# A two-layer graph network: GpSimd waits for the last gather of the group in front before it issues a group's first gather

## Chip, cores and metric

One Trainium2 chip, one core. The metric is device microseconds of one launch, median of several runs.

## The reference, cut to what matters

Both layers gather a row per edge, transform it, and sum by destination node. `src` and `dst` hold 106,250 edges (sorted by `dst`), `x` is 6250 x 256, all float32.

```python
# layer 0: gathered row of x, edge row, relu, sum by destination
msg = jax.nn.relu(x[src] + edge_attr)
agg = jax.ops.segment_sum(msg, dst, num_segments=x.shape[0])
...   # two dense products with norms and a GELU, node by node; x = layernorm(x + result)

# layer 1: gathered row, edge row, product, GELU, product, mean by destination
h = node_embeddings[src] + edge_embeddings
h = jax.nn.gelu(h @ W1m + b1m, approximate=False)
messages = h @ W2m + b2m
agg = jax.ops.segment_sum(messages, dst, num_segments=n) / jnp.maximum(deg, 1.0)
...   # two dense products with a GELU, and two layer norms, node by node
```

## The kernel before

The edges are cut into G = 104 groups of 1024, a group into 4 pairs of 128-edge tiles (M = 416 pairs), and the edges are passed over twice, once for each layer. GpSimd does nearly nothing but gather: two indirect DMAs a pair (128 rows of 1 KB each) into one of the 16 slots of `m_all`, from `x` in the first pass and from `y_scratch` (layer 1's node rows already multiplied by `W1m`) in the second. Each slot has its own landing semaphore `m_in`, to which each gather adds 16. GpSimd issues a gather once its slot is free again: in the first pass when TensorE has summed the pair 16 places earlier (`pair_summed`), in the second when VectorE has added it to the product (`added`). So the gathers run up to 16 pairs, four groups, ahead of their use. SyncE streams edge rows (first pass) and transposed edge rows (second) into a ring of 8 slots, and the node stages of each layer are woven between the pairs.

Of the kernel before, what the change touches and what calls it, by code (L numbers as in the profile page):

```python
# [19 lines left out]
PAIRS = TILES // 2  # L20
# [5 lines left out]
ROUND = 16  # L26
# [77 lines left out]
def build(nc, x, xT, src, dst, edge, edgeT, w1T, w2T, w1m, w2mT, w1u, w2u, vt, vr, out):  # L104
# [9 lines left out]
    ROUNDS = R + 1  # L114
# [66 lines left out]
    with ExitStack() as ctx:  # L181
# [6 lines left out]
        def sems(name, n):  # L188
            return [sem(f"{name}{i}") for i in range(n)]
# [142 lines left out]
        e_in, m_in = sems("e_in", ERING), sems("m_in", ROUND)  # L332
# [85 lines left out]
        def tile_of(i, s):  # L418

            return 1 if known(i) and ROUND * i + s == M - PAIRS else 0  # L420
# [137 lines left out]
        @block.gpsimd  # L558
        def _(pool):
            def gather(table, sources, n, first=0):  # L560
                g, j = divmod(n, PAIRS)
                for t in range(first, 2):
                    u = 2 * j + t
                    pool.indirect_dma_start(  # L564
                        out=m_sb[n % ROUND][:, t, :], out_offset=None, in_=table,
                        in_offset=bass.IndirectOffsetOnAxis(ap=sources(g, u), axis=0),
                    ).then_inc(m_in[n % ROUND], 16)

            pool.iota(iota_i[:], pattern=[[1, WIN]], base=0, channel_multiplier=0).then_inc(consts_made, 1)
            pool.iota(place[:], pattern=[[1, 1]], base=0, channel_multiplier=1).then_inc(consts_made, 1)  # L570
            pool.memset(ident[:], 0.0).then_inc(consts_made, 1)
            pool.memset(eps[:], EPS).then_inc(consts_made, 1)
            pool.memset(root[:], -0.5).then_inc(consts_made, 1)
            pool.wait_ge(consts_made, 5)
            pool.affine_select(out=ident[:], in_=ident[:], compare_op=ALU.not_equal, fill=1.0, base=0,
                               pattern=[[-1, P]], channel_multiplier=1).then_inc(consts_made, 1)
            pool.wait_ge(src_first, 16)
            for n in range(2 * PAIRS):
                gather(x, lambda g, u: src_0[:, g, u:u + 1], n)
            pool.wait_ge(lists_made, 2)  # L580
            for n in range(2 * PAIRS, M):
                if n >= ROUND:
                    pool.wait_ge(pair_summed, n - ROUND + 1)
                gather(x, lambda g, u: src_p[:, u, g:g + 1], n)

            def deviation(m, rows, at, n):

                pool.tensor_tensor(m.ve[0:rows, at], m.mv[0:rows, at, 1], eps[0:rows, at], ALU.add).then_inc(eps_added, 1)
                pool.wait_ge(eps_added, n)
                pool.tensor_tensor(m.rs[0:rows, at], m.ve[0:rows, at], root[0:rows, at], ALU.pow).then_inc(rooted, 1)  # L590

            def deviation_x(e, at, steps, n):

                pool.wait_ge(x_dev[e], steps)
                deviation(small_x[e], chunks[R + e][1], slice(at, at + 1), n)

            deviation_x(0, 0, 2, 1)
            deviation_x(1, 0, 2, 2)

            pool.wait_ge(lists_made, 4)  # L600
            pool.wait_ge(pair_summed, M)
            pool.wait_ge(y_out, 16 * C)
            for n in range(M):
                if n == 12:

                    pool.wait_ge(xab_out, 32 * C)
                    pool.wait_ge(a_clear, C)
                if n >= ROUND:
                    pool.wait_ge(added, M + n - ROUND + 1)
                gather(y_dram, lambda g, u: src_u[:, u, g:g + 1], n, tile_of(*divmod(n, ROUND)))  # L610


            rows = CHUNK // BLK
            pool.wait_ge(b_dev, DEV_B * (R - 1) + 2)
            pool.wait_ge(b_o, R - 2)
            deviation(small_n, rows, slice(0, 2 * BLK), 3)
            pool.wait_ge(b_dev, DEV_B * (R - 1) + 5)
            pool.wait_ge(b_o, R - 1)
            deviation(small_n, rows, slice(BLK, 2 * BLK), 4)
            deviation_x(0, 0, 6, 5)  # L620
            deviation_x(0, 1, 9, 6)
            deviation_x(1, 0, 6, 7)
            deviation_x(1, 1, 9, 8)
# [1000 lines left out]
```

## Time and profile before

| what | us |
|---|---|
| median of 3 runs | 2635.34 (2629.53 to 2636.87) |
| the profiled execution | 2639.7, its span 2637.9 |
| PE busy (matmul) | 2056.9 (78%) |
| POOL busy (GpSimd) | 1633.8 (62%) |
| DVE busy (VectorE) | 1457.6 (55%) |
| ACT busy (ScalarE) | 1310.1 (50%) |
| from 100 to 1200 us (first pass): DMA share, granted clock | 0.82, 0.91 |
| from 1300 to 2500 us (second pass): DMA share, granted clock | 0.63, 0.88 |

Busy is the time in which an engine runs instructions other than register, branch, semaphore and DMA-issuing ones. The indirect gathers of GpSimd do count: a gather's time is that of writing its descriptors, not of the transfer. The DMA share is the mean busy share of the 16 DMA engines, and the granted clock is TensorE's, as a part of full speed.

### The profile page before, as it was taken

How to read it: one execution, taken by the hardware profiler on the slowest of the kernel's cores; microseconds unless marked ns; L12 is line 12 of the kernel's file. 1: busy time of each engine (PE TensorE's matmuls, PEld its weight loads, DVE VectorE, ACT ScalarE, POOL GpSimd, SP SyncE). 2: the span in 40 equal slices, each digit the busy share in tenths (PEclk: the TensorE clock that was granted, in tenths of full speed). 3: DMA queues.
4: the chain of work that ended last, by engine and by line, in shares of the span. 5: the costliest groups of instructions: out<-in, count | busy, mean ns of one | idle time of the engine just before them, and what ended most of it. 6: DMA issues, size and time to landing. Idle time of an engine off the chain costs nothing.

```text
span 2637.9 us, 37413 instructions
## 1 busy us (share of the span) xinstructions
PE 2056.9 (78%) x9234; PEld 1657.5 (63%) x9234; DVE 1457.6 (55%) x3208; ACT 1310.1 (50%) x2691; POOL 1633.8 (62%) x1689
## 2 busy tenths in 40 slices
PE   3788878788787887878458788788788778787887
PEld 3566656566565666666346666666666667666666
DVE  4355555554545545455335666666665666666665
ACT  4555555555555555555234454444444444445453
POOL 6666666666666666663466666566666666566650
PEclk8899989999898998989768988898898899889887
DMA  6788888888888888886556666666666566666661
GB/s 214 248 278 268 268 260 263 274 266 268 264 261 274 264 272 261 263 271 215 154 150 180 182 188 189 176 183 182 188 184 180 175 182 190 176 176 188 185 190 45
DMA packets 347352, 566.93 MB, mean 215 GB/s; under 512 B 48104, under 2 KB 213604, under 8 KB 347284
## 3 DMA queue, kind: packets, MB, share of 16 engines
q1 hardware_dynamic: 267098, 347.29, 43.0%
q0 software_dynamic: 79824, 218.08, 26.9%
q10 hardware_dynamic: 362, 0.85, 0.1%
q8 instruction: 18, 0.29, 0.0%
q14 instruction: 50, 0.41, 0.0%
HBM read 499.54 MB, written 66.49 MB: 215 GB/s over the span
## 4 chain that ended last, share of the span: by engine, by line
PE 41%; another core or an unknown queue 18%; issue 16%; DVE 14%; ACT 6%; DVEq 4%; ACTq 1%; POOL 0%; POOLq 0%
PE bank L999 12%; PE bank L1055 9%; PE bank L1024 6%; PE bank L1072 4%; DVE m_lo L1325 3%; PE bank L896 3%; PE bank L969 2%; DVE m_all L1307 2%; DVE sel L1250 2%; ACT m_all L739 2%; DVEq L1269 2%; PE bank L981 2%; PE bank L948 2%; DVE bank L1319 1%
## 5 line engine op out<-in xcount | busy, mean ns | idle before, releaser
L564 POOL DMA_INDIRECT m_all<-y_scratch,src_u x831 | 807.2, 971 | 484.3 <-DVE bank L1319 249.3
L564 POOL DMA_INDIRECT m_all<-in_x,src_p x816 | 802.6, 984 | 396.8 <-issue 218.3
L999 PE MATMUL bank<-m_all,sel 128*128 128x257 f32 x1664 | 494.1, 421 | 142.1 <-ACT m_all L739 84.9
L1055 PE MATMUL bank<-w1m_sb,e_all 128*128 128x256 f32 x2076 | 583.3, 423 | 20.8 <-issue 20.5
L1319 DVE TENSOR_TENSOR bank<-bank,m_all 128x512 f32<-128x512 f32 x416 | 289.7, 696 | 445.0 <-remote 243.7
L999 PEld LDWEIGHTS bank<-m_all,sel 128*128 128x128 f32 x1664 | 326.3, 207 | 253.4 <-issue 160.6
L1072 PE MATMUL bank<-m_lo,sel 128*128 128x256 f32 x831 | 289.1, 367 | 250.6 <-DVE m_lo L1325 177.1
L1055 PEld LDWEIGHTS bank<-w1m_sb,e_all 128*128 128x128 f32 x2076 | 423.0, 216 | 81.1 <-issue 25.8
L1024 PE MATMUL bank<-w1m_sb,ez 128*128 128x256 f32 x1248 | 366.6, 421 | 118.4 <-issue 118.3
L774 ACT ACTIVATE m_hi<-bank 128x512 fp32r<-128x512 f32 x416 | 248.0, 596 | 293.7 <-DVE bank L1319 141.9
L1024 PEld LDWEIGHTS bank<-w1m_sb,ez 128*128 128x128 f32 x1248 | 255.7, 210 | 182.2 <-issue 143.4
L1072 PEld LDWEIGHTS bank<-m_lo,sel 128*128 128x128 f32 x831 | 173.2, 208 | 300.1 <-issue 207.2
L739 ACT ACTIVATE m_all<-m_all 128x512 f32<-128x512 f32 x416 | 261.9, 630 | 190.1 <-DVE m_all L1307 112.3
L1263 DVE TENSOR_TENSOR acc<-acc,bank 128x240 f32 (+1 forms) x208 | 75.1, 361 | 484.0 <-remote 298.9
L1307 DVE TENSOR_TENSOR m_all<-bank,m_all 128x512 f32<-128x512 f32 x416 | 283.0, 687 | 64.9 <-ACT bank L735 38.9
L765 ACT COPY bank<-e_all 128x256 f32<-128x256 f32 x208 | 99.1, 476 | 396.5 <-remote 228.9
L1325 DVE TENSOR_TENSOR m_lo<-bank,m_hi 128x512 fp32r<-128x512 f32 x416 | 284.0, 683 | 16.9 <-ACT bank L775 10.8
L775 ACT ACTIVATE bank<-bank 128x512 f32<-128x512 f32 x416 | 246.4, 592 | 0.0
L735 ACT COPY bank<-e_all 128x512 f32<-128x512 f32 x416 | 242.9, 584 | 0.7 <-issue 0.7
L1072 PE MATMUL bank<-m_hi,sel 128*128 128x256 f32 x831 | 233.9, 301 | 7.4 <-issue 7.1
L749 ACT COPY zc<-bank 128x512 f32<-128x512 f32 x104 | 60.9, 586 | 330.5 <-remote 219.3
L1072 PEld LDWEIGHTS bank<-m_hi,sel 128*128 128x128 f32 x831 | 175.9, 212 | 10.0 <-issue 6.5
(176 smaller groups left out, 2030.9 us busy)
## 6 DMA issues: line engine op xcount, KB each, us to landing
e_all<-in_edge SPq DMA_DIRECT2D x416, 256.0 KB
e_all<-in_edgeT SPq DMA_DIRECT2D x208, 256.0 KB
ez<-in_edgeT SPq DMA_DIRECT2D x104, 384.0 KB
z_scratch<-zc SPq DMA_DIRECT2D x104, 384.0 KB
e_all<-z_scratch SPq DMA_DIRECT2D x104, 256.0 KB
e_all<-in_edgeT SPq DMA_DIRECT2D x104, 128.0 KB
e_all<-z_scratch SPq DMA_DIRECT2D x104, 128.0 KB
m_all<-y_scratch,src_u POOLq DMA_INDIRECT x831
```

The costliest lines, as they stand in the source:

```text
L564: pool.indirect_dma_start(out=m_sb[n % ROUND][:, t, :], out_offset=None, in_=table, in_offset=bass.IndirectOffsetOnAxis(ap=sources(g, u), ...
L735: act.copy(e_bank(s)[:], e_all[:, s % ERING, :]).then_inc(e_moved, 1)
L739: act.activation(m_sb[s], m_sb[s], ACT.Relu).then_inc(act_made, 1)
L774: act.activation(hi, z, ACT.Gelu).then_inc(act_high, 1)
L775: act.activation(z, z, ACT.Gelu).then_inc(act_made, 1)
L999: return pe.matmul(psum[:, 0:D + 1], selection[:, u, :].bitcast(F32), m_all[:, slot, u % 2, 0:D + 1], start=(u == 0), stop=(u == TILES - 1 ...
L1024: pe.matmul(ahead_bank[a // 2][:, a % 2 * D:(a % 2 + 1) * D], ez_sb[q % 2][:, k, a * P:(a + 1) * P], w1m_sb[:, k, :], start=(k == 0), stop ...
L1055: last = pe.matmul(z_bank(s)[:, t * D:(t + 1) * D], eT_sb[s % ERING][:, k, t * P:(t + 1) * P], w1m_sb[:, k, :], start=(k == 0), stop=(k == ...
L1072: last = pe.matmul(bank[q % 2][:, 0:D], sel[q % 2][:, u, :], part[s % ZBANKS][:, t * D:(t + 1) * D], start=(u == 2 * j + tile_of(i, s) and ...
L1307: dve.tensor_tensor(m_sb[s], e_bank(s)[:].rearrange("p (t d) -> p t d", d=D), m_sb[s], ALU.add).then_inc(added, 1)
L1319: dve.tensor_tensor(z if in_place else m, z, m, ALU.add).then_inc(done, 1)
L1325: dve.tensor_tensor(lo, z, hi.bitcast(F32), ALU.subtract).then_inc(act_low, 1)
```

## The change

Ahead of the first gather of each group (`n` a multiple of 4), GpSimd also waits for `m_in` of the pair in front, until both gathers of that pair have landed. In the first pass this holds for groups 2 to 103, in the second for groups 1 to 103. No instruction on another engine changes.

```diff
@@ -578,7 +578,14 @@
             for n in range(2 * PAIRS):
                 gather(x, lambda g, u: src_0[:, g, u:u + 1], n)
             pool.wait_ge(lists_made, 2)
+            def landed(n, again):
+
+                earlier = 2 * 16 * ROUNDS if again else 0
+                pool.wait_ge(m_in[(n - 1) % ROUND], earlier + 2 * 16 * ((n - 1) // ROUND + 1))
+
             for n in range(2 * PAIRS, M):
+                if n % (PAIRS) == 0:
+                    landed(n, False)
                 if n >= ROUND:
                     pool.wait_ge(pair_summed, n - ROUND + 1)
                 gather(x, lambda g, u: src_p[:, u, g:g + 1], n)
@@ -605,6 +612,8 @@
 
                     pool.wait_ge(xab_out, 32 * C)
                     pool.wait_ge(a_clear, C)
+                if n % (PAIRS) == 0 and n:
+                    landed(n, True)
                 if n >= ROUND:
                     pool.wait_ge(added, M + n - ROUND + 1)
                 gather(y_dram, lambda g, u: src_u[:, u, g:g + 1], n, tile_of(*divmod(n, ROUND)))
```

## Rows read from the trace of the kernel before

**Rows 1.** Line 564: duration min/median/max in ns, first and last start in us.

```profile
L564 POOL DMA_INDIRECT m_all<-y_scratch,src_u x831: 943/949/1600, 1278.7 to 2563.1; - x167
L564 POOL DMA_INDIRECT m_all<-in_x,src_p x816: 943/949/1598, 29.4 to 1224.4; - x164
```

**Rows 2.** The page's costliest groups: busy us, mean ns | idle before, releaser.

```profile
L564 POOL DMA_INDIRECT m_all<-y_scratch,src_u x831 | 807.2, 971 | 484.3 <-DVE bank L1319 249.3
L564 POOL DMA_INDIRECT m_all<-in_x,src_p x816 | 802.6, 984 | 396.8 <-issue 218.3
```

**Rows 3.** Timeline where the second pass starts: start us, us, engine, line, [idle before].

```profile
1280.15 0.95 POOL L564 DMA_INDIRECT m_all<-y_scratch,src_u  x1 [0.30 <-issue]
...
1282.66 0.95 POOL L564 DMA_INDIRECT m_all<-y_scratch,src_u  x1 [0.30 <-issue]
...
1284.90 0.70 DVE L1319 TENSOR_TENSOR bank<-bank,m_all 128x512 f32<-128x512 f32 x1 [3.21 <-DMA m_all<-y_scratch,src_u]
...
1289.04 0.70 DVE L1319 TENSOR_TENSOR bank<-bank,m_all 128x512 f32<-128x512 f32 x1 [2.72 <-DMA m_all<-y_scratch,src_u]
```

## The prediction

> In both passes the group's period is set by the PE, VectorE and ScalarE chain; GpSimd runs ahead of it and then waits for a free slot, so its idle time costs nothing today. But it has little to spare. The gathers of the first pass start from 29.4 to 1224.4 us, 102 groups, or 11.7 us a group; those of the second from 1278.7 to 2563.1 us, 104 groups, or 12.35 us [rows 1]. Eight gathers of 0.984 or 0.971 us with seven gaps of 0.30 us fill 9.97 and 9.87 us of that [rows 2, 3]. So only about 1.75 and 2.5 us stay free in a period.
>
> The change removes no work and adds one wait a group for a transfer's landing, right behind the last gather's issue, where nothing hides it. Where VectorE waited for gathers, it started 3.8 us after the pair's last gather was issued to its end (1281.10 to 1284.90 us), and 5.4 us after it the next time (1283.61 to 1289.04 us), with the loads of the second pass's start in the way [rows 3]. Either is more than is free. GpSimd's own chain then sets the period, and the slots ahead don't help, since it is the rate that falls.
>
> I take 4.1 us for the landing in steady state, an estimate near the lower of the two. The first pass goes to 14.1 us a group, 2.35 more over 102 waits, 240 us. The second goes to 14.0 us, 1.6 more over 103 waits, 168 us. The sum is some 410 us, 3045 us in all. The bounds: 3.2 us of landing gives 3045 - 205 x 0.9, about 2860; 5.0 us gives about 3230. I trust the middle of that more.
>
> It would end not slower if a landing in steady state took no longer than the idle time that GpSimd has in a period already, under 1.75 us, the two at the start having been held up by that stage's loads; the time would then stay at 2635 us.
>
> I predict 3045 us, 2900 to 3200, with chances of 0.02 for faster, 0.04 for no change and 0.94 for slower.

## The result and the profile after

| | before | after |
|---|---|---|
| median, us | 2634.47 (2626.09 to 2640.3, 10 runs) | 2770.22 (2757.76 to 2789.95, 10 runs) |
| ratio | | 1.0525, 95% interval 1.0495 to 1.0555 |
| span of the profiled execution | 2637.9 | 2785.9 |
| gathers of the first pass, first to last start | 29.4 to 1224.4 | 29.5 to 1440.2 |
| period of a group there (over 102 groups) | 11.72 | 13.83 |
| gathers of the second pass | 1278.7 to 2563.1 | 1462.6 to 2747.0 |
| period of a group there (over 104 groups) | 12.35 | 12.35 |
| first to last add of gathered rows by VectorE, first pass | 36.5 to 1258.6 (1222.1) | 36.1 to 1443.9 (1407.8) |
| the same, second pass | 1284.9 to 2605.4 (1320.5) | 1468.7 to 2756.1 (1287.3) |

The kernel is 5.3% slower: the first pass lost 186 us by VectorE's adds, and the second gained 33. The periods in the table are first to last start over the number of groups, some 0.03 to 0.05 us less than from one group's start to the next. The gathers of the changed kernel, by line (duration in ns, first and last start in us), then the page's groups (busy us, mean ns of one | idle before, releaser), and the two engines' rows where the second pass starts:

```profile
L564 POOL DMA_INDIRECT m_all<-y_scratch,src_u x831: 943/949/1631, 1462.6 to 2747.0; - x167
L564 POOL DMA_INDIRECT m_all<-in_x,src_p x816: 943/949/1565, 29.5 to 1440.2; - x164
```

```profile
L564 POOL DMA_INDIRECT m_all<-in_x,src_p x816 | 793.2, 972 | 622.0 <-DMA m_all<-in_x,src_p 386.8
L564 POOL DMA_INDIRECT m_all<-y_scratch,src_u x831 | 809.5, 974 | 481.3 <-DMA m_all<-y_scratch,src_u 230.2
...
L1316 DVE TENSOR_TENSOR m_all<-bank,m_all 128x512 f32<-128x512 f32 x416 | 287.3, 691 | 702.5 <-DMA m_all<-in_x,src_p 640.9
```

```profile
1463.98 0.95 POOL L564 DMA_INDIRECT m_all<-y_scratch,src_u  x1 [0.30 <-issue]
...
1468.72 0.70 DVE L1328 TENSOR_TENSOR bank<-bank,m_all 128x512 f32<-128x512 f32 x1 [3.19 <-DMA m_all<-y_scratch,src_u]
...
1471.51 0.95 POOL L564 DMA_INDIRECT m_all<-y_scratch,src_u  x1 [0.30 <-issue]
...
1475.23 0.95 POOL L564 DMA_INDIRECT m_all<-y_scratch,src_u  x1 [2.77 <-DMA m_all<-y_scratch,src_u]
```

The first two rows answer to [rows 1]: the first pass grew by 216 us on GpSimd, the second not at all. The next answer to [rows 2]. In the first pass GpSimd's idle time went from 396.8 to 622.0 us, and the wait for a landing ended 386.8 us of it; in the second it stayed (484.3 and 481.3 us), only that a landing ends most of it where VectorE did before. VectorE, which had not waited for a gather in the first pass, now waits 640.9 us for them. The last rows answer to [rows 3]. VectorE again starts 3.8 us after the first pair's last gather was issued (1464.93 to 1468.72), but GpSimd's own wait at the next boundary took 2.77 us.

The waits of the changed kernel show how long a landing took, counted from the end of the last gather's issue (us in total, times, longest):

```profile
POOL m_all L564 <- DMA m_all<-in_x,src_p: 386.8, 96, 6.5
POOL m_all L564 <- DMA m_all<-y_scratch,src_u: 230.2, 92, 4.3
```

That is 386.8 / 96 = 4.03 us in the first pass and 230.2 / 92 = 2.50 us in the second.

Where the 148 us between the two spans lie, by VectorE's adds: 1407.8 - 1222.1 = 186 us more in the first pass, 1320.5 - 1287.3 = 33 us less in the second, and some 4 us less around them. The 33 us lie in the second pass's first 16 pairs: from the first add to the seventeenth it took 81.6 us before and 49.8 us after.

### The profile page after: what moved, and what is told of

The parts are those of the page before. It is cut to its first block, busy times and chain, and to the rows that moved or that the text cites. A ratio compares the mean times of both kernels' runs of the same rounds, so it can differ in the third digit from the quotient of the medians.

```text
span 2785.9 us, 37614 instructions
## 1 busy us (share of the span) xinstructions
PE 2115.2 (76%) x9234; PEld 1695.3 (61%) x9234; DVE 1478.3 (53%) x3208; ACT 1319.4 (47%) x2691; POOL 1626.7 (58%) x1689
## 4 chain that ended last, share of the span: by engine, by line
POOL 33%; issue 31%; PE 16%; DMA 6%; DVE 6%; another core or an unknown queue 4%; ACT 2%; DVEq 1%; ACTq 0%; POOLq 0%
POOL m_all L564 32%; PE bank L1064 5%; DMA m_all<-in_x,src_p 4%; PE bank L1008 3%; PE bank L1081 2%; DMA m_all<-y_scratch,src_u 2%; DVE m_lo L1334 2%; PE bank L1033 1%; PE bank L978 1%; PE bank L990 1%; DVE bank L1328 1%; PE bank L905 1%; ACT bank L784 1%; DMA win_i<-in_dst 1%
## 5 line engine op out<-in xcount | busy, mean ns | idle before, releaser
L564 POOL DMA_INDIRECT m_all<-in_x,src_p x816 | 793.2, 972 | 622.0 <-DMA m_all<-in_x,src_p 386.8
L564 POOL DMA_INDIRECT m_all<-y_scratch,src_u x831 | 809.5, 974 | 481.3 <-DMA m_all<-y_scratch,src_u 230.2
L1008 PE MATMUL bank<-m_all,sel 128*128 128x257 f32 x1664 | 527.1, 445 | 376.1 <-issue 251.6
L1316 DVE TENSOR_TENSOR m_all<-bank,m_all 128x512 f32<-128x512 f32 x416 | 287.3, 691 | 702.5 <-DMA m_all<-in_x,src_p 640.9
L1008 PEld LDWEIGHTS bank<-m_all,sel 128*128 128x128 f32 x1664 | 333.5, 216 | 514.7 <-issue 367.2
L1033 PEld LDWEIGHTS bank<-w1m_sb,ez 128*128 128x128 f32 x1248 | 263.3, 214 | 61.7 <-issue 17.2
L978 PE MATMUL bank<-node,wmu_sb 128*128 128x242 f32 x400 | 105.2, 385 | 0.9 <-issue 0.9
```

The costliest lines, as they stand in the source:

```text
L564: pool.indirect_dma_start(out=m_sb[n % ROUND][:, t, :], out_offset=None, in_=table, in_offset=bass.IndirectOffsetOnAxis(ap=sources(g, u), ...
L1008: return pe.matmul(psum[:, 0:D + 1], selection[:, u, :].bitcast(F32), m_all[:, slot, u % 2, 0:D + 1], start=(u == 0), stop=(u == TILES - 1 ...
L1033: pe.matmul(ahead_bank[a // 2][:, a % 2 * D:(a % 2 + 1) * D], ez_sb[q % 2][:, k, a * P:(a + 1) * P], w1m_sb[:, k, :], start=(k == 0), stop ...
L1316: dve.tensor_tensor(m_sb[s], e_bank(s)[:].rearrange("p (t d) -> p t d", d=D), m_sb[s], ALU.add).then_inc(added, 1)
```

## Experiments

Six of the seven kernels below were timed in rounds with the kernel before on the same chip. Each ratio is to that one. In the first four it took 2632.36 us, in the last three 2655.04.

**The wait in the first pass only**

```diff
-                if n % (PAIRS) == 0 and n:
-                    landed(n, True)
```

> The landing wait stays in the first pass and is taken out of the second. Theory A: the first pass alone carries the loss, 102 periods that grow from 11.72 to 13.8 us, less about 30 us since the run-ahead of GpSimd is used up, so some 185 us; and the second pass's wait had given some 33 us back. So 2634 + 185 = about 2820 us, slower than the changed kernel's 2770. Rival B: the second pass's wait is worth nothing either way and the 33 us between the two profiles there is chance, so about 2770 us.

Measured: 2802.37 us, ratio 1.0639 (1.0594 to 1.0683), 170 us more than before and 32 us more than with both waits. The period of the first pass was 13.85 us. Theory A holds: the first pass carries the loss, and the second pass's wait had given something back.

**The wait in the second pass only**

```diff
-                if n % (PAIRS) == 0:
-                    landed(n, False)
```

> The landing wait stays in the second pass alone. Theory A: a landing there (2.5 us) fits into the idle time that GpSimd has in a period already (2.5 us), and the stall at the start of the second pass, where VectorE stood 26.7 us and ScalarE 41.6 us, goes: about 2600 us, 25 to 40 us under the kernel before. Rival B: 2634 us within 0.3%. The prediction on record had 168 us more for this pass: 2800 us.

Measured: 2597.52 us, ratio 0.9862 (0.9822 to 0.9903), 35 us faster than before. From the first add of the second pass to the seventeenth it took 50.7 us; in the kernel with the wait in the first pass only, as in the kernel before, it took 81.6 us. The two halves sum to 170 - 35 = 135 us, the 136 us of the whole change.

**The wait at every second group**

```diff
-                if n % (PAIRS) == 0:
+                if n % (2 * PAIRS) == 0:
...
-                if n % (PAIRS) == 0 and n:
+                if n % (2 * PAIRS) == 0 and n:
```

> The landing wait stands ahead of every second group only, in both passes. Theory A (the loss is a rate: eight gathers and the landing in series against the period the other engines keep): two groups take 20.0 + 4.0 us in the first pass, 12.0 us a group against 11.72, 30 us over the pass, which the run-ahead of some 35 us swallows: the first pass's adds by VectorE last as long as before (1222 us) or up to 20 us longer, and the whole is 2600 to 2650 us. Rival C (each wait costs what it costs, so half the waits cost half): 2634 + 68 = about 2702 us.

Measured: 2746.23 us, ratio 1.0446 (1.0406 to 1.0487), 114 us more. Both theories missed, and A by most: no run-ahead absorbed anything. GpSimd's first gathers of three successive groups of the first pass (start, us | idle before and what ended it):

```profile
604.21 0.95 POOL L564 DMA_INDIRECT m_all<-in_x,src_p  x1 [2.29 <-DMA m_all<-in_x,src_p]
...
615.80 0.94 POOL L564 DMA_INDIRECT m_all<-in_x,src_p  x1 [1.89 <-PE bank L1008]
...
630.28 0.94 POOL L564 DMA_INDIRECT m_all<-in_x,src_p  x1 [4.77 <-DMA m_all<-in_x,src_p]
```

Right after a group that began late by a landing, GpSimd still waits 1.89 us for its slot. Were it behind the other engines, its slot would be free. Over the whole pass:

```profile
L564 POOL DMA_INDIRECT m_all<-in_x,src_p x816: 940/946/1584, 29.2 to 1317.2; - x164
```

The period was 12.63 us, near the middle (12.78) of the 11.72 without and the 13.83 with a wait at every group. So in this pass GpSimd's series, eight gathers and a pause, is what the period consists of, with or without the change.

**As many waits, for a pair that has long landed**

```diff
-                pool.wait_ge(m_in[(n - 1) % ROUND], earlier + 2 * 16 * ((n - 1) // ROUND + 1))
+                pool.wait_ge(m_in[(n - 1 - PAIRS) % ROUND], earlier + 2 * 16 * ((n - 1 - PAIRS) // ROUND + 1))
...
-                if n % (PAIRS) == 0 and n:
+                if n % (PAIRS) == 0 and n > PAIRS:
```

> As many waits as in the change, at the same places, but for the pair five in front, issued at least 10 us earlier, not for the pair just issued. Theory A (only the exposed landing costs): no idle time beyond that of before, 2634 us within 0.3%, with the stall at the start of the second pass as before. Rival D (it is the added wait instruction or a sampling of the landing semaphores that costs, about 1 us each): up to 2770 us.

Measured: 2660.01 us, ratio 1.0106 (1.0066 to 1.0147), 28 us more. The waits found their pair landed and mostly cost nothing by themselves: of the 101 starts of a group in the first pass behind another gather, 62 came 0.30 or 0.31 us after it, as any other gather does, and only 7 came 0.62 or 0.63 us after it, as the second row here:

```profile
611.59 0.95 POOL L564 DMA_INDIRECT m_all<-in_x,src_p  x1 [0.30 <-issue]
613.17 0.94 POOL L564 DMA_INDIRECT m_all<-in_x,src_p  x1 [0.62 <-issue]
```

The period of the first pass grew from 11.72 to 11.94 us, over 102 groups 22 of the 28 us. The gathers of that pass, first here and then in the kernel before:

```profile
L564 POOL DMA_INDIRECT m_all<-in_x,src_p x816 | 814.1, 998 | 408.6 <-issue 229.4
L564 POOL DMA_INDIRECT m_all<-in_x,src_p x816 | 802.6, 984 | 396.8 <-issue 218.3
```

About half of the 23 us are longer gathers (814.1 against 802.6 us) and half is idle time (408.6 against 396.8 us). The pauses also moved: 48 of 102 groups had one in their middle, where 7 had before. What made the 22 us is open; seven gaps that are 0.32 us longer make 2 us. Theory A was wrong to expect nothing. Rival D's size, up to the whole loss, is refuted: with as many waits at nearly the same places and no landing to wait for, 28 of the 136 us are left.

**Less work for TensorE in the first pass**, in the kernel before

```diff
             def ahead(i, q, a):
...
-                for k in range(KD):
+                for k in range(1):
...
-                              w1m_sb[:, k, :], start=(k == 0), stop=(k == KD - 1))
+                              w1m_sb[:, k, :], start=(k == 0), stop=True)
```

> The kernel before, no landing wait. In the first pass the product that is made ahead for the second takes one matmul a tile, not two (half of the product is left out), so TensorE has some 1.75 us less to do a group of 11.7 us (366.6 us busy halved, over 104 groups). Theory A (GpSimd's own series, eight gathers and a pause of 1.75 us, sets the period already in the kernel before): 2634 us within 0.7%. Rival B (the chain of TensorE, VectorE and ScalarE sets it, as the prediction had it): 90 to 180 us less, 2450 to 2545 us.

Measured: 2648.89 us, ratio 0.9974 (0.9963 to 0.9986), 6 us less. It is theory A's outcome. The test is weaker than planned, because the granted clock fell with the work. The kernel before, then this one, in the first pass (stretch: its length, then busy us of PE, PEld, DVE, ACT and POOL, with instructions; granted clock, DMA share, GB/s):

```profile
100.00:1200.00 1100.00, 874.09 (x3717) 690.15 (x3718) 563.87 (x1230) 599.08 (x1242) 736.62 (x749) 0.91 0.82 266
```

```profile
100.00:1000.00 900.00, 654.38 (x2572) 507.12 (x2571) 454.78 (x988) 485.19 (x1005) 596.03 (x608) 0.85 0.81 264
```

TensorE was busy 79% of a period of 11.72 us, 9.3 us, and now 73% of 11.81, 8.6 us: only 0.7 us less a group. Had TensorE's chain set the period, that would have been some 70 us over the pass; the whole kernel gained 6. The period is no shorter than before; that it is 0.8% longer is no more than the kernel before differs between the two sets of rounds (2655.0 against 2632.4 us, 0.9%).

**One gather a pair in the first pass**, in the kernel before (the landing counts that VectorE waits for are changed to match)

```diff
-                gather(x, lambda g, u: src_p[:, u, g:g + 1], n)
+                gather(x, lambda g, u: src_p[:, u, g:g + 1], n, 1 if n >= ROUND else 0)
```

> The kernel before, no landing wait. From pair 16 on, the first pass gathers one tile of a pair and not both (the other keeps old rows, so the sums are of other data): GpSimd writes four gathers a group, not eight, some 5 us less, and all other engines do what they did. Theory A (GpSimd's series sets the period of 11.75 us): the period falls to what TensorE needs, 9.3 us busy a group, so 9.5 to 10.8 us, and the whole to 2420 to 2530 us. Rival B (the other engines' chain sets it, GpSimd has slack): 2634 us within 0.7%.

Measured: 2307.19 us, ratio 0.8696 (0.8676 to 0.8716), 348 us less. The same view of its first pass:

```profile
100.00:1000.00 900.00, 822.74 (x4035) 703.79 (x4033) 610.76 (x1344) 631.26 (x1318) 412.58 (x422) 0.98 0.87 290
```

Its gathers of the first pass:

```profile
L564 POOL DMA_INDIRECT m_all<-in_x,src_p x416: 943/947/1572, 29.5 to 893.7; - x139
```

VectorE's adds of the first pass took 892.9 us, 8.6 us a group; the second pass took what it did before (1326.6 us). With four gathers less a group for GpSimd and nothing less for the other engines, TensorE went from 79 to 91% busy at a granted clock of 0.98, and the DMA share rose from 0.82 to 0.87. So neither the other engines nor the DMA engines were at their limit at 11.72 us. The gain is larger than theory A's own range: the clock rose too, and TensorE's busy time fell from 9.3 to 7.9 us a group.

**Half the edge loads in the first pass, and the second pass gathers from x**, in the changed kernel

```diff
-                    sp.dma_start(e_sb[n % ERING], edge_rows(n + ERING)).then_inc(e_in[n % ERING], 16)
+                    sp.dma_start(e_sb[n % ERING][:, 0:1, :], edge_rows(n + ERING)[:, 0:1, :]).then_inc(e_in[n % ERING], 16)
...
-                gather(y_dram, lambda g, u: src_u[:, u, g:g + 1], n, tile_of(*divmod(n, ROUND)))
+                gather(x, lambda g, u: src_u[:, u, g:g + 1], n, tile_of(*divmod(n, ROUND)))
```

> The changed kernel, with two things that each act on one pass. From pair 8 on, SyncE loads only the first of the two edge tiles of a pair in the first pass (128 KB in place of 256 KB; the other tile keeps old rows, so the sums are of other data), and the second pass gathers from x, not from y_scratch (again other data, as many rows). Theory A: a landing in the first pass takes 4.0 us and in the second 2.5 because of SyncE's loads beside it, so in the first pass GpSimd's mean wait falls to 3.2 us or less and a period from 13.8 to 13.0 us or less (80 us or more off the whole); in the second pass it stays at 2.5 us. Rival B: it is the table (x's rows land later than y_scratch's): the first pass stays at 4.0 us and the second rises to about 4.0.

Measured, one run: 2734.64 us. GpSimd's waits for landings (us in total, times), and the first pass in the view above:

```profile
  DMA m_all<-in_x,src_p: 320.6, 95
  DMA m_all<-in_x,src_u: 224.5, 93
```

```profile
100.00:1000.00 900.00, 664.40 (x2744) 517.76 (x2743) 426.29 (x905) 444.05 (x909) 529.86 (x548) 0.91 0.65 199
```

The first is 3.37 us a wait and the second 2.41. In the second pass a landing from x took 2.41 us against 2.50 from `y_scratch`: the table is not what matters, and rival B falls. In the first pass it fell from 4.03 to 3.37 us and the period from 13.83 to 13.15. The loads beside the gathers lengthen a landing, but theory A had asked for 3.2 us or less: half of the edge rows explain 0.66 of the 1.53 us between the passes, and what makes the rest is open.

## Why the prediction missed: the right direction, but a landing mis-sized for one pass and no account of the run-ahead

**Main cause of the measured outcome.** The time rose from 2634 to 2770 us because GpSimd's own series sets the period of the first pass, and the wait lengthened its pause. A group was eight gathers (9.97 us) and a pause of some 1.75 us for a free slot. It became eight gathers (9.88 us) and a wait of 4.03 us for a landing. The period went from 11.72 to 13.83 us. With the wait in the first pass alone the kernel took 2802.4 us against 2632.4 (ratio 1.0639), and with it in the second alone 2597.5 us (0.9862).

**That the other engines' chain set the period before, and GpSimd's idle time cost nothing: wrong.** Three runs show it. Half the gathers of the first pass taken from the kernel before made it 348 us faster (2307.2 against 2655.0), though every other engine did the same work. TensorE's work cut by some 0.7 us a group in that pass gave 6 us. And with the landing wait at every second group, GpSimd still had to wait for its slot at the groups between, and the period was 12.63 us. The pause was no slack, since the signal that ended it came at the same short distance behind GpSimd's own last gather. The kernel before, at one group boundary ("remote" marks a wait for which the view finds no instruction that had just ended):

```profile
611.66 1.03 PE L999 MATMUL bank<-m_all,sel 128*128 128x257 f32 x4
611.82 0.94 POOL L564 DMA_INDIRECT m_all<-in_x,src_p  x1 [0.30 <-issue]
613.07 0.95 POOL L564 DMA_INDIRECT m_all<-in_x,src_p  x1 [0.30 <-issue]
615.60 0.59 ACT L749 COPY zc<-bank 128x512 f32<-128x512 f32 x1 [5.29 <-remote]
615.62 0.41 DVE L1263 TENSOR_TENSOR acc<-acc,bank 128x240 f32 x1 [6.67 <-remote]
615.70 0.38 SPq L461 DMA_DIRECT2D ez<-in_edgeT  x1
615.75 0.95 POOL L564 DMA_INDIRECT m_all<-in_x,src_p  x1 [1.73 <-remote]
```

TensorE's sum ended at 612.7 us, and its signal (`pair_summed`) is on record at 615.50. ScalarE, VectorE, SyncE and GpSimd all waited for it and all went on between 615.60 and 615.75, 2.9 us after the sum and 1.6 us after GpSimd's burst had ended at 614.0. So it was in general: from 100 to 1200 us 121 of 124 signals of matmuls that ended 6 us or more into a run of gathers came late, a median 3.7 us after their matmul and 1.6 us after the last gather of the run. With half the gathers, none of 294 came late. GpSimd's pause ended with a signal that its own burst seems to have kept back. This step was wrong in kind but did not make the miss by itself: where a landing takes longer than the pause, both readings give the same longer period. It would have misled for any smaller change, as it did in the expectation that a wait at every second group costs little: it cost 114 of the 136 us.

**Eight gathers at 9.97 and 9.87 us a group: right.** After the change they took 0.972 and 0.974 us each, 9.88 and 9.89 us with seven gaps of 0.30.

**4.1 us for a landing in both passes: right for the first, and for the second the step that failed.** It was 4.03 us in the first pass (386.8 us over 96 waits) and 2.50 us in the second (230.2 over 92). The 4.1 was drawn from two starts of VectorE right where the second pass begins, among that stage's loads; they stood for a busy stretch and not for that pass. As the second pass had a pause of 2.5 us in its period of 12.35 already, the wait took that pause's place: the period stayed at 12.35 us. The term of 168 us was zero. The first pass's landing depends on the loads beside it: with half of the edge rows left out it fell to 3.37 us, while gathering from another table left the second pass's as it was (2.41 us). By the Trainium skill, DMA: Bandwidth & Descriptors, "Anatomy of one DMA — SWDGE (gpsimd) path", a transfer issued by GpSimd takes some 2.0 us and its bytes over 436e3, an estimate of 2.3 us for 128 KB. The second pass's 2.50 us, counted from the end of the gather's 0.95 us of issue, are near it (3.45 us from its start are not so near); the first pass's 4.03 us are not, and there the measurement decides. By the Trainium skill, DMA: Bandwidth & Descriptors, "SWDGE vs HWDGE vs iDMA", each DMA engine takes turns between GpSimd's queue and the other engines' queues. That the landing shrank when SyncE loaded less agrees with that.

**240 us more in the first pass, 2.35 us over 102 waits: near, but counted on the wrong clock.** The gathers took 216 us longer (2.11 us a group). The work behind them took 186 us longer, because it had run 34 us behind the last gather (1224.4 to 1258.6 us) and ran 4 us behind it after (1440.2 to 1443.9). A kernel whose producer loses its lead gets the lead back once, at the end of the pass.

**The opening of the second pass was not in the sum, and gave 33 us back.** In the kernel before, GpSimd wrote gathers from 1278.7 to 1333.7 us without a pause, and VectorE, TensorE and ScalarE stood for 27 to 42 us:

```profile
1325.77 0.70 DVE L1319 TENSOR_TENSOR bank<-bank,m_all 128x512 f32<-128x512 f32 x1 [26.66 <-remote]
...
1327.12 0.58 PE L1072 MATMUL bank<-m_lo,sel 128*128 128x256 f32 x1 [27.95 <-issue]
...
1340.55 0.38 ACT L765 COPY bank<-e_all 128x256 f32<-128x256 f32 x1 [41.64 <-remote]
```

With a landing wait at each group the longest wait of VectorE there was 3.8 us, and the first 16 pairs took 49.8 us, not 81.6. Every kernel that had the wait at each group of the second pass had the short opening (50 us), and every one that had not had the long one (82 us), also those with a wait at every second group or for a pair long landed (84 and 85 us). So it is the pauses within the burst that count, and a pause at every second group was not enough.

**The sum.** Predicted 408 us, measured 148 between the two profiles: 186 in the first pass, -33 in the second, -4 or so around them. The range, 2900 to 3200 us, began 130 us above the time; the sum's own lower bound, with 3.2 us for a landing, was 2860 and still too high, as it charged the second pass too. The counter-case, a landing no longer than the idle time of a period, was true of one of the two passes; it was priced for both or none.

## What to carry to other kernels

An engine that waits a little in each period has slack only if what it waits for would have come as early without its work. Look whether the release comes at the same short distance behind the engine's own last instruction, period after period, and how long after the end of the work that gives it; then test it by taking work out of that engine's series. Take the price of a wait from each stage that will pay it, not from one place and least from a stage's start. And where a producer with a lead is slowed, count the end of the stage at its consumer: the lead is returned there once.

## What the runs showed of the hardware that was not expected

TensorE's signals came late while GpSimd wrote gather after gather, and the other engines' did not. In the first pass of the kernel before (100 to 1200 us) 261 of TensorE's 285 recorded signals came over 0.3 us after the end of their matmul, a median 1.9 us over all; of VectorE's 341 and ScalarE's 357 none did (median 0.01 us). With half the gathers in that pass none of TensorE's 294 was late (median 0.014 us), though the DMA engines were busier. The ends of matmuls are modelled and some records are missing, but the same reading gives 0.014 us where nothing holds a signal up.

Whether a signal was late went with how long GpSimd had been writing without a pause. In the second pass of the changed kernel (1560 to 2700 us) 68 of 74 signals were prompt where the matmul ended in the first 4 us of a run of gathers, and 156 of 162 were late where it ended 6 us or more into one; the late ones came a median 1.6 us after the run's last gather. In its first pass, where the wait for the landing put most matmuls into the first 6 us of a run or into the pause, 110 of 110 in those first 6 us were prompt. One group does not follow this: in the first pass of the kernel before, 40 of 44 signals of matmuls that ended in the first 4 us of a run were late too, by a median 1.2 us, right behind the signals kept back by the run in front.

At the opening of the second pass `z_made` came at 1325.75 and 1340.45 us for products whose last matmuls ended at 1296.8 and 1298.1, 29 and 42 us before, while GpSimd wrote 44 gathers in a row. The first came within the burst and the second 6.7 us after its end, so the end of the writing is not all that lets a signal go. How the one holds the other up is not shown.

The granted clock moved against the work. With less for TensorE to do in a period that did not shrink it fell from 0.91 to 0.85, and with TensorE 91% busy it was 0.98; so a cut of 1.75 us in TensorE's work, by its durations before, came out as 0.7 us.
